# A state-space mixer on one core: the scan's result stays in PSUM, and the product with C reads it there

## The diff under test

The scan writes its result over the decay that it read, in PSUM, and no longer over `ring`. The product with C reads the state there and comes one pair of states later: `scan_group` becomes `scan_pair` and `weigh`, which alternate. `da` gets DA = 3 banks, and the matrix products of the front half keep RING = 2. ACT refills a bank when the product has read it (`gated`, counted now by pairs) and after it has itself copied the two last columns out of it (`keep`, now inside `decay`, 128x2 from PSUM). POOL's slot of `ring` comes free with the scans. TensorE and SP count `gated` by pairs; SP stores the last state in step 2 of a round where it was step 1.

```diff
+PAIRS = KI * NS // 2
+DA = 3
...
-RING = 3
+RING = 2
...
-        da = [ctx.enter_context(nc.psum_tensor(f"da{i}", [P, 2, T], F32)) for i in range(2)]
+        da = [ctx.enter_context(nc.psum_tensor(f"da{i}", [P, 2, T], F32)) for i in range(DA)]
...
+        def place(par, i):
+            return par * PAIRS + i
+        def da_pair(par, i):
+            return da[place(par, i) % DA]
+        def held(par, i):
+            x = place(par, i)
+            return DA if x >= DA else x + 2 * PAIRS - max(y for y in range(2 * PAIRS) if y % DA == x)
...
-                    if step == 1 and scan and (not isinstance(r, int) or r >= 2):
-                        wait(kept, s * STEPS)
+                    if step == 2 and scan and (not isinstance(r, int) or r >= 2):
+                        wait(kept, s * PAIRS)
...
-                        after(pool, gated, q - NG + 1)
-                        after(pool, kept, q - NG + 1)
+                        after(pool, scanned, (q - NG + 1) * GROUP)
...
-            def decay(s, j, g):
+            def decay(s, j, g, par):
                 if g == 0:
                     after(act, delta_done, s * KI + j + 1)
-                for n in range(g * GROUP, (g + 1) * GROUP):
-                    e = (s * KI + j) * NS + n
-                    if n % 2 == 0:
-                        after(act, scanned, e - GROUP + 2)
-                    act.activation(da_slot(n), delta[:, j % 2, :], ACT.Exp,
-                                   scale=neg_a[:, j * NS + n:j * NS + n + 1]).then_inc(da_done, 1)
+                for i in range((j * NG + g) * 2, (j * NG + g) * 2 + 2):
+                    slot = da_pair(par, i)
+                    before = i - held(par, i)
+                    after(act, gated, s * PAIRS + before + 1)
+                    if not isinstance(s, int) or s * PAIRS + before >= 0:
+                        keep(s, before, par, slot)
+                        after(act, kept, s * PAIRS + i - DA + 1)
+                    for n in (0, 1):
+                        col = 2 * i + n
+                        act.activation(slot[:, n, :], delta[:, j % 2, :], ACT.Exp,
+                                       scale=neg_a[:, col:col + 1]).then_inc(da_done, 1)
...
-                act.activation(state_out[par][:, i:i + GROUP], ring[:, g, :, T - 1], ACT.Copy).then_inc(kept, 1)
+                act.activation(out[:, col:col + 2], slot[:, :, T - 1], ACT.Copy).then_inc(kept, 1)
...
-                after(pe, gated, k * NG + g + 1)
+                after(pe, gated, 2 * (k * NG + g + 1))
...
-            def scan_group(s, j, g, par):
+            def scan_pair(s, i, par):
+                k = s * KI + i // (NS // 2)
+                g = i // 2 % NG
+                if i % 2 == 0:
+                    after(dve, dbx_done, k * NG + g + 1)
+                after(dve, da_done, s * KI * NS + 2 * i + 2)
+                slot = da_pair(par, i)
+                for n in (0, 1):
+                    col = 2 * i + n
+                    dve.tensor_tensor_scan(slot[:, n, :], slot[:, n, :], ring[:, g, i % 2 * 2 + n, :],
+                                           state_in[par][:, col:col + 1], ALU.mult, ALU.add).then_inc(scanned, 1)
+            def weigh(s, i, par):
...
+                if i % 2 == 0:
+                    after(dve, summed, q - NG + 1)
+                after(dve, scanned, s * KI * NS + 2 * i + 2)
+                half = i % 2 * 2
+                dve.tensor_tensor(hc[:, g, half:half + 2, :], da_pair(par, i)[:, :, :], cc[par][:, n:n + 2, :],
+                                  ALU.mult).then_inc(gated, 1)
...
-                        scan_group(s, *divmod(step, NG), 1 - par)
+                        scan_pair(s, 2 * step, 1 - par)
+                        if step:
+                            weigh(s, 2 * step - 1, 1 - par)
+                        elif not isinstance(r, int) or s >= 1:
+                            weigh(s - 1, PAIRS - 1, par)
+                        scan_pair(s, 2 * step + 1, 1 - par)
+                        weigh(s, 2 * step, 1 - par)
```

More of the change, by code:

```diff
@@ L133, in mixer_pass @@
         dtp = ctx.enter_context(nc.psum_tensor("dtp", [P, 2, T], F32))
-        def da_slot(n):
-            return da[(n // 2) % 2][:, n % 2, :]
+        def place(par, i):
[5 more added lines that the diff above has]
+            return DA if x >= DA else x + 2 * PAIRS - max(y for y in range(2 * PAIRS) if y % DA == x)
         params_in, win_in, winz_in, wx_in = sem("params_in"), sem("win_in"), sem("winz_in"), sem("wx_in")
@@ L242, in load_carried @@
                 wait(state_loaded, 16 * r)
-                wait(gated, (r - 1) * STEPS)
+                wait(scanned, (r - 1) * KI * NS)
                 sp.dma_start(state_in[par][:, :], d["state"][r]).then_inc(state_loaded, 16)
@@ L269, in broadcast_bc @@
                     sp.dma_start(bb[par][:, n0:n0 + GROUP, :], all_rows(d["bc"][r], n0)).then_inc(bb_in[g], 16)
-                    wait(gated, used)
+                    wait(gated, 2 * used)
                     sp.dma_start(cc[par][:, n0:n0 + GROUP, :], all_rows(d["bc"][r], NS + n0)).then_inc(cc_in[g], 16)
@@ L394, in softplus_log, with keep @@
                 act.activation(spl[:, j % 2, :], spl[:, j % 2, :], ACT.Ln, bias=1.0).then_inc(sp_step, 1)
-            def decay(s, j, g):
+            def decay(s, j, g, par):
                 if g == 0:
                     after(act, delta_done, s * KI + j + 1)
-                for n in range(g * GROUP, (g + 1) * GROUP):
-                    e = (s * KI + j) * NS + n
-                    if n % 2 == 0:
-                        after(act, scanned, e - GROUP + 2)
-                    act.activation(da_slot(n), delta[:, j % 2, :], ACT.Exp,
-                                   scale=neg_a[:, j * NS + n:j * NS + n + 1]).then_inc(da_done, 1)
-            def keep(s, j, g, par):
-                q = (s * KI + j) * NG + g
-                if j == 0 and g == 0:
+                for i in range((j * NG + g) * 2, (j * NG + g) * 2 + 2):
[9 more added lines that the diff above has]
+                                       scale=neg_a[:, col:col + 1]).then_inc(da_done, 1)
+            def keep(s, i, par, slot):
+                if i == 0:
                     after(act, state_saved, 16 * (s - 1))
-                after(act, scanned, (q + 1) * GROUP)
-                i = j * NS + g * GROUP
-                act.activation(state_out[par][:, i:i + GROUP], ring[:, g, :, T - 1], ACT.Copy).then_inc(kept, 1)
+                out = state_out[par] if i >= 0 else state_out[1 - par]
+                col = 2 * (i % PAIRS)
+                act.activation(out[:, col:col + 2], slot[:, :, T - 1], ACT.Copy).then_inc(kept, 1)
             def take_y(s, j):
@@ L466, in body @@
                     if scan:
[L467 to L471, removed]
+                        decay(s, j, g, 1 - par)
                         if g == 2 and j >= 1:
@@ L487, in _ @@
             rounds(act, body)
-            keep(CHUNKS - 1, KI - 1, NG - 1, (CHUNKS - 1) % 2)
             take_y(CHUNKS - 1, KI - 1)
@@ L617, in silu @@
                 dve.tensor_tensor(xc[par][:, j, :], xc[par][:, j, :], sig[:, j % SIGS, :], ALU.mult).then_inc(xc_done, 1)
-            def scan_group(s, j, g, par):
[L620 to L630, removed]
-                    after(dve, cc_in[g], 16 * (s + 1))
[L632 to L638, removed]
+            def scan_pair(s, i, par):
[9 more added lines that the diff above has]
+                                           state_in[par][:, col:col + 1], ALU.mult, ALU.add).then_inc(scanned, 1)
@@ new lines, in weigh @@
+            def weigh(s, i, par):
+                j, n = divmod(2 * i, NS)
+                q = s * STEPS + i // 2
+                g = i // 2 % NG
+                if j == 0 and i % 2 == 0:
+                    after(dve, cc_in[g], 16 * (s + 1))
+                if i % 2 == 0:
[4 more added lines that the diff above has]
+                                  ALU.mult).then_inc(gated, 1)
@@ L660, in _ @@
             rounds(dve, body)
+            weigh(CHUNKS - 1, PAIRS - 1, (CHUNKS - 1) % 2)
 def ffn_pass(nc, d, name, src, dst, mixer):
```

## What the kernel has to compute

```python
delta = jax.nn.softplus(dt_lo @ dt_proj_w.T + dt_proj_b)
negA = -jnp.exp(A_log)
def step(h, inp):
    d_t, x_t, B_t, C_t = inp
    dA = jnp.exp(d_t[:, :, None] * negA[None])
    h = dA * h + (d_t * x_t)[:, :, None] * B_t[:, None, :]
    y_t = jnp.einsum('bdn,bn->bd', h, C_t)
    return (h, y_t)
last_state, y_lbd = lax.scan(step, h0, xs)
y = y + x_ld * D[None, None, :]
```

## The kernel as it stood

| what | value |
|---|---|
| median of 3 runs | 4622.69 us |
| the profiled execution (a separate one; its time is its span) | 4620.9 us |
| VectorE busy, share of the span | 3188.6 us, 69% |
| TensorE matmul busy | 3511.4 us, 76% |
| ACT busy | 1993.0 us, 43% |
| POOL busy | 1776.9 us, 38% |
| first scan to last scan | 852.5 to 3554.5 us |

### One profiled run, no edit

How to read it: one execution, slowest core, us unless ns; L and a number is a source line. 1 busy time by engine, 2 the same in 40 slices (tenths; PEclk the granted TensorE clock), 3 DMA queues, 4 the chain that set the end, 5 groups by cost and what they waited for, 6 DMA issues and landing times. The chain is left out here.

```text
span 4620.9 us, 61369 instructions
## 1 busy us (share of the span) xinstructions
PE 3511.4 (76%) x19584; PEld 2877.3 (62%) x19584; DVE 3188.6 (69%) x4386; ACT 1993.0 (43%) x5220; POOL 1776.9 (38%) x1199
## 2 busy tenths in 40 slices
PE   7999998667657557657657657656653699999999
PEld 7999997545435445445535535544533588888888
DVE  3222221699999999999999999999998322222222
ACT  4333332455545545545545545545544333222222
POOL 0101011465565655656565565656564000000000
PEclk9999998878778778768778778778755899999999
DMA  2000001110110110111111011011010311111111
GB/s 94 27 18 27 18 27 70 54 52 21 50 53 21 50 60 20 44 60 34 33 57 52 17 55 54 18 52 53 13 49 33 114 55 54 54 54 46 40 50 37
DMA packets 127107, 207.08 MB, mean 45 GB/s; under 512 B 42256, under 2 KB 63760, under 8 KB 126736
## 3 DMA queue, kind: packets, MB, share of 16 engines
q1 hardware_dynamic: 126864, 204.35, 13.1%
HBM read 151.97 MB, written 52.35 MB: 44 GB/s over the span
## 5 line engine op out<-in xcount | busy, mean ns | idle before, releaser
L562 PE MATMUL yps<-ident,hc 128*128 128x128 f32 x4096 | 755.6, 345 | 895.6 <-DVE hc L636 887.1
L404 ACT ACTIVATE da<-delta,neg_a 128x256 f32<-128x256 f32 x2048 | 892.7, 468 | 1260.1 <-DVE ring L628 1257.7
L628 DVE TENSOR_TENSOR_SCAN ring<-da,state_in,ring 128x256 f32<-128x256 f32 x2048 | 1364.2, 725 | 33.6 <-POOL ring L360 17.4
L360 POOL TENSOR_TENSOR ring<-dx,bb 128x1024 f32<-128x1024 f32 x512 | 1321.0, 2602 | 117.6 <-DVE hc L636 113.8
L562 PEld LDWEIGHTS yps<-ident,hc 128*128 128x128 f32 x4096 | 615.4, 178 | 1080.4 <-DVE hc L636 1033.6
L636 DVE TENSOR_TENSOR hc<-ring,cc 128x512 f32<-128x512 f32 x1024 | 1099.8, 1113 | 0.0
L341 POOL TENSOR_TENSOR delta<-spl,spr 128x256 f32<-128x256 f32 x128 | 100.0, 781 | 914.8 <-ACT spl L394 914.8
L931 PE MATMUL first_mm<-first_h1hi,first_w2hi 128*128 128x256 f32 x1024 | 289.4, 283 | 9.1 <-DVE first_h1lo L1002 8.2
L931 PE MATMUL second_mm<-second_h1hi,second_w2hi 128*128 128x256 f32 x1024 | 287.9, 281 | 2.5 <-DVE second_h1lo L1002 2.5
L931 PE MATMUL first_mm<-first_h1lo,first_w2hi 128*128 128x256 f32 x1024 | 288.8, 282 | 0.0
L931 PE MATMUL first_mm<-first_h1hi,first_w2lo 128*128 128x256 f32 x1024 | 288.7, 282 | 0.0
(11 more groups left out here) (147 smaller groups left out, 6665.1 us busy)
## 6 DMA issues: line engine op xcount, KB each, us to landing
bb<-scratch_bc SPq DMA_DIRECT2D x64, 512.0 KB, 7.6
cc<-scratch_bc SPq DMA_DIRECT2D x64, 512.0 KB, 8.3
scratch_z<-zt SPq DMA_DIRECT2D x64, 256.0 KB, 2.0
scratch_y<-yt SPq DMA_DIRECT2D x64, 256.0 KB, 2.2
second_z<-scratch_z SPq DMA_DIRECT2D x32, 512.0 KB, 4.5
second_y<-scratch_y SPq DMA_DIRECT2D x16, 1024.0 KB, 7.0
first_x<-in_x SPq DMA_DIRECT2D x16, 512.0 KB, 3.6
scratch_x<-first_o SPq DMA_DIRECT2D x16, 512.0 KB, 2.8
```

The source lines that it names most:

```text
L360: pool.tensor_tensor(ring[:, g, :, :], dx[:, j % 2, :].rearrange("p (o t) -> p o t", o=1).to_broadcast([P, GROUP, T]), bb[1 - par][:, g * ...
L404: act.activation(da_slot(n), delta[:, j % 2, :], ACT.Exp, scale=neg_a[:, j * NS + n:j * NS + n + 1]).then_inc(da_done, 1)
L562: last = pe.matmul(y[:, a, :], hc[:, g, n, a * P:(a + 1) * P], ident[:, :], is_transpose=True, start=False, stop=(g == NG - 1 and n == GRO ...
L628: dve.tensor_tensor_scan(h, da_slot(n), h, state_in[par][:, i:i + 1], ALU.mult, ALU.add).then_inc(scanned, 1)
```

## Expected

VectorE was taken as the bound, busy 169.18 of 170 us a chunk. The product's -434, the scan's +41 and da's +24 summed to -369 us, giving 4252 us, range 4140 to 4420.

## Measured

The edit saved 8.4% of the run time.

Four runs of each kernel on the same chip: 4622.37 us before (4618.7 to 4623.31), 4233.18 us with the change (4230.15 to 4235.26). The ratio is 0.916, 95% interval 0.915 to 0.917: 389 us faster, where 370 was forecast, and inside the range. The profiled execution has a span of 4230.7 us, 390.2 less than before.

What follows compares the result with a forecast made beforehand.

Steps and rivals of the forecast that it cites:

- hc and the scan: VectorE's product with C reading PSUM, 0.65 us for 1.074, -434 us; its scan writing PSUM, 0.02 us each, +41 us.
- xc, sig and xhat: VectorE's instructions with SBUF operands alone: some 196 of their 301 us are waiting; +29 to -98 possible, 0 taken.
- the wait at step 25 and 26: At step 25 ACT waits for projection xp, then has some 2.8 us of work; 0.2 us late a chunk.
- one pair later: On VectorE each product waits for a scan that ended two instructions earlier: nothing on the path.
- the 24 us for da: VectorE's waits for ACT to refill da's three banks: 1.5 us a chunk x 16, +24 us, ends 0 and +150.
- Steps 4, 12, 17 and 21: ACT's other work makes da late: 0.5 us at step 4, 0.4 at 17, 0.2 each at 12 and 21.
- the product of pair i-3: Refilling da for pair i needs this product, a copy and two exps: 1.85 us, against VectorE's 2.6; it fits.
- Two banks for products: TensorE's product waits for ACT's read of two uses ago, but the step covers it: cost 0.
- Rival 1: VectorE's scan pays for a PSUM write what ACT pays, at most 0.06 us each: 4334 us, chance 0.13.
- rival 3: A scan with input and output in one bank takes turns, 0.31 us a scan: slower, 4846 us, chance 0.05.
- rival 4: POOL holds VectorE's product with C all the same: 4686 us, chance 0.02.
- Rival 2: Front half becomes the bound: four products lie open in 8 of 32 steps, 192 us, so 4444 us; chance 0.11.

Runs made afterwards that it cites:

- e2: The kernel before with POOL's product B x dx cut to one column after the first block, the scan reading rows of C instead: 3996.94 us.
- e4: The kernel before with 2 banks in place of 3 for the matrix products, nothing else: 4647.08 us, ratio 1.005.
- e1: The kernel before with VectorE's new order alone, scans and products alternating by pairs, data left in SBUF: 4651.92 us, ratio 1.006.
- e9: The changed kernel with ACT reading xp one step later, in step 26, TensorE's list as it was: 4176.82 us, ratio 0.904.
- e5: The changed kernel with the product with C reading ring (SBUF) again in place of da, POOL waiting for it too: 4677.61 us, ratio 1.012.
- e6: The changed kernel with 2 banks of da in place of 3, and 3 for the matrix products: 5214.32 us, ratio 1.127.

## Looking back

### Why the prediction was right

- *hc and the scan*: -434 and +41, together -393. Busy time fell by 441, of which xc, sig and xhat have +6 (300.9 to 307.1): -447 for the two. By lines it looks different (hc -413, scan +56), because an instruction's tail lies under the next one: with scans and products in turn more of the overlap falls between two lines. Counted in the trace from the end of the instruction before, the products lost 463 us and the scans gained 17: a product takes 0.58 us of VectorE's time where 0.65 was put, less than the low bound of 0.63. The scan's write cost 8 ns and not 20. Both were mis-sized in the same direction, by 54 us in all. hc from PSUM has a median of 671 ns, the unheld one from SBUF 676 (e2). The Trainium skill ("VectorE: DVE Perf Modes", section "The TRN2 errata — SBUF-src ops pay a fixed extra latency per instruction") has 120 fixed cycles from PSUM against 58 from SBUF; the 65 ns more that the prediction estimated from this do not show.
- *The step that failed is the wait at step 25 and 26*: forecast 0.2 us a chunk, 2.95 measured in each of 15 chunks (44.3 in all). The prediction let xp start with xc's end and put "one pair later" down at nothing on the path. The product of step 22's second pair is what TensorE's transposes wait for, and xp stands behind them. Behind xc's end xp starts 0.1 us later in the kernel before, 0.1 with two product banks (e4), 3.7 with the order alone (e1) and 3.0 to 3.7 in the changed kernel (in each of 15 chunks). The order alone already has 30.4 us of the wait, and e9 takes all of it away.
- *The rest of the 24 us for da* did not come where it was put either. Steps 4, 12, 17 and 21, with 21 of the 24, show no wait. Of the 18.6 us at the start of chunks, 14.9 are 13 waits of 1.14 to 1.15 us, on the first two pairs of every second chunk. 3 banks don't divide the 128 pairs of two chunks, so the count of banks starts anew there, and these pairs take a bank that was used two pairs before and not three (`held` gives 2): the prediction's "the product of pair i-3" is not true of them. The other 3.7 us stay open.
- With all this the waits of VectorE in the stretch rose by 51 us, not 24. Of the 54 us more from hc and the scan, the waits took back 27, and xc, sig and xhat 6: that the forecast is only some 20 us off is in part luck.
- *Two banks for products*, forecast 0, cost the kernel before 23 us (e4). At step 26 the kernel before waits 5.5 us, with two product banks 17.0 (e4), with the order alone 30.4 (e1), and the changed kernel 44.3. If the two add, the order has 25 of the rise and the banks 12.
- *xc, sig and xhat*, forecast 0: +6 in sum, but not row by row: xc -28, sig +9, xhat +26.
- *POOL*: its product became shorter by itself, 2602 to 2380 ns. With hc's one operand back in SBUF it is 2579 (e5): the holding worked both ways.
- Rival 1 (a PSUM write costs VectorE what it costs ACT) falls with 8 ns against 60; rival 3 (slower: turns in one bank) with a scan of 738 ns against 725; rival 4 with hc's maximum of 684 ns. Rival 2 (two product banks make the front half the bound) is there in small: its condition alone cost 23 us in the kernel before (e4), well under its 192.

### What to carry to other kernels

A row whose mean is far above its median is worth a look at the other engines at that moment: here two SBUF tensors on VectorE met GpSimd's work, and one operand in PSUM took 1024 instructions out of its way. A result that stays in a buffer longer needs a further buffer there (e6: 590 us without it), and a count of buffers that doesn't divide the round can leave one fewer where the count starts anew (14.9 us here). And when an instruction is moved later, look in every queue that waits for it at what stands behind the waiter, not only at the waiter.

### What the runs showed that was not expected

- VectorE writing a scan over its own PSUM input costs 8 ns in 730, where ACT's exp into PSUM has 60 ns more than into SBUF (the two exps also take their scale in different ways).
- Being held depends on where in POOL's row an instruction falls: xhat took 666 ns in the middle of step 1 and 1870 at its end (medians).
- When one held instruction was taken off VectorE, another was held more: xc gained 47 of the 94 us that sig left. POOL had 136.6 us more to do in that run, and whether this or the shorter list of VectorE did it was not separated.
